# Two attention layers on one core: 32 units written out instead of loops, two residual buffers, biases of q and k added by the evictions

**Profile.** The page is one execution under the profiler, slowest core; times in us unless marked ns, Lnnn a source line. Parts: engine busy times, 40 slices in busy tenths (PEclk is TensorE's granted clock), DMA queues, the critical chain, the costliest instruction groups (busy, mean ns, idle before and its releaser), DMA issues.

```text
span 1416.7 us, 29865 instructions
## 1 busy us (share of the span) xinstructions
PE 1322.8 (93%) x7562; PEld 587.7 (41%) x7562; DVE 1087.3 (77%) x3013; ACT 1152.2 (81%) x2142; POOL 1153.9 (81%) x798
## 2 busy tenths in 40 slices
PE   4899999999999999999999899999999999999974
PEld 1334444444434444444444344444444444444322
DVE  4877888888878788888888877777877777777741
ACT  2388888888878788888889789898998989998850
POOL 4188798989989899899999888788887878898770
PEclk9899999999999999999999999999999999999997
DMA  6222232342332332232333143333233333322111
GB/s 178 75 61 78 61 98 77 96 105 77 77 94 82 91 105 82 73 94 84 91 106 101 42 123 93 96 105 90 79 89 95 83 91 104 105 77 65 58 46 61
DMA packets 104593, 123.62 MB, mean 87 GB/s; under 512 B 20512, under 2 KB 70688, under 8 KB 104480
## 3 DMA queue, kind: packets, MB, share of 16 engines
q1 hardware_dynamic: 104480, 122.47, 31.9%
HBM read 54.01 MB, written 17.30 MB: 50 GB/s over the span
## 4 chain that ended last, share of the span: by engine, by line
PE 74%; issue 8%; DVE 5%; ACT 5%; POOL 4%; DMA 1%; SPq 1%; DVEq 0%; ACTq 0%; POOLq 0%
PE pv L900 15%; PE score_k L876 14%; PE score_q L886 13%; PE work L936 10%; PE work L951 5%; PE score_k L875 5%; PE work L967 4%; PE work L913 4%; ACT prob L630 3%; PE work L920 2%; POOL half_sum L508 2%; DVE unused L689 1%; POOL prob_sum L512 1%; DVE x_res L742 1%; PE work L959 1%
## 5 line engine op out<-in xcount | busy, mean ns | idle before, releaser
L689 DVE CUSTOM_DVE_ANT_0 unused<-score_q,mask_q 128x512 bf16<-128x512 f32 x1024 | 683.9, 685 | 244.8 <-PE score_q L886 215.1
L630 ACT ACTIVATE prob<-score_k 128x512 f32<-128x512 f32 x1024 | 582.8, 590 | 127.2 <-PE score_k L876 126.1
L508 POOL TENSOR_TENSOR half_sum<-prob 128x1024 f32<-128x1024 f32 x252 | 600.8, 2384 | 61.9 <-ACT prob L630 39.7
L512 POOL TENSOR_TENSOR prob_sum<-half_sum 128x512 f32<-128x512 f32 x252 | 337.2, 1338 | 107.1 <-PE work L913 89.8
L876 PE MATMUL score_k<-stack 97*128 97x512 f16 x1024 | 392.6, 384 | 17.1 <-ACT score_k L605 12.8
L886 PE MATMUL score_q<-stack 96*128 96x512 f16 x1024 | 392.7, 384 | 16.9 <-DVE row_max L689 15.4
L605 ACT ACTIVATE score_k<-mask_k 128x512 f32<-128x512 bf16 x589 | 351.6, 600 | 17.7
L900 PE MATMUL pv<-prob,v 128*32 128x512 f32 x2048 | 253.3, 614 | 2.8 <-DVE x_res L720 2.8
L876 PEld LDWEIGHTS score_k<-stack 97*128 97x128 f16 x1024 | 99.6, 97 | 212.3 <-issue 99.3
L875 PE MATMUL score_k<-mask_k,ident_b 128*128 128x512 bf16 x435 | 165.8, 381 | 2.8 <-ACT prob L630 2.6
L886 PEld LDWEIGHTS score_q<-stack 96*128 96x128 f16 x1024 | 100.9, 98 | 130.1 <-DVE row_max L689 47.3
(11 more groups left out here) (90 smaller groups left out, 1366.6 us busy)
## 6 DMA issues: line engine op xcount, KB each, us to landing
stack<-qk_parts SPq DMA_DIRECT2D x384, 128.0 KB, 2.4
x_in<-x SPq DMA_DIRECT2D x32, 512.0 KB, 5.9
recip<-recip_rows SPq DMA_DIRECT2D x64, 256.0 KB
x_res<-x SPq DMA_DIRECT2D x32, 512.0 KB, 3.9
x<-x_res SPq DMA_DIRECT2D x16, 512.0 KB, 3.0
out<-x_res SPq DMA_DIRECT2D x16, 512.0 KB, 3.2
prob<-w_qkv SPq DMA_DIRECT2D x2, 768.0 KB, 7.2
prob<-adj SPq DMA_DIRECT2D x1, 1024.0 KB, 7.7
```

Source lines behind the costliest of these rows:

```text
L508: pool.tensor_tensor(half_sum[:], prob[:, h, 0:2, :], prob[:, h, 2:4, :], ALU.add).then_inc(half_done, 1)
L512: pool.tensor_tensor(prob_sum[:, h, :], half_sum[:, 0, :], half_sum[:, 1, :], ALU.add).then_inc(sum_done, 1)
L630: nc.scalar.activation(prob[:, s, q, :], score_k[(4 * s + q) % K_BANKS][:], ACT.Exp, scale=1.0 / ROOT).then_inc(prob_done, 1)
L689: nc.vector.tensor_tensor_reduce(out=unused[:, q % 2, :], in0=score_q[q % 2][:], in1=mask_q[:, q, :], scale=1.0, scalar=-3.0e38, op0=ALU.a ...
```

**Starting point.**

| what | value |
|---|---|
| time, median of 3 runs (lowest to highest) | 1419.09 us (1417.48 to 1419.35) |
| the profiled execution: time, span | 1418.46 us, 1416.7 us |
| TensorE busy, share of the span | 1322.8 us, 93% |
| VectorE busy | 1087.3 us, 77% |
| ScalarE busy | 1152.2 us, 81% |
| GpSimd busy | 1153.9 us, 81% |
| mean granted clock of TensorE | 0.980 |
| 160 to 600 us (layer 0, looped): TensorE, GpSimd busy | 425.98, 397.39 of 440 us |
| 600 to 690 us (layer 0, written out): TensorE, GpSimd busy | 88.11, 84.05 of 90 us |
| 690 to 1200 us (mostly layer 1): TensorE, ScalarE busy | 494.01, 453.37 of 510 us |
| starts of 512-column matmuls back to back (394.62, 394.84 us) | 0.22 us apart |
| TensorE waited for: scores by query for row maxima | 15.4 us in 21 waits |
| transposes for the projection's eviction | 9.1 us in 14 waits |
| a bias matmul for VectorE's bias rows, in the opening | 3.7 us in 1 wait |

**Computes.**

```python
def layernorm(x): m, v = mean(x), var(x); return (x - m) / sqrt(v + 1e-5)

# layer 0
h = maximum(layernorm(x), 0)
q, k, v = split(h @ w_qkv)                          # 8 heads of 32, no biases
p = softmax(where(adj == 0, -inf, (q @ k.T) / sqrt(32)))
o = concat(p @ v) @ w_proj + b_proj
x = x + o + layernorm(o) * gamma + beta
# layer 1
h = maximum(layernorm(x), 0)
q, k, v = h @ Wq + bq, h @ Wk + bk, h @ Wv + bv
p = softmax((q @ k.T) / sqrt(32) + (1 - adj) * -1e9)
x = x + concat(p @ v) @ Wo + bo
```

**Change tried.** The loops and the register counters go, and every step is written out for each engine. `x_res` becomes two buffers with a semaphore each. The biases of q and k come in as one column per tile and are added by the two evictions of a projection tile (ScalarE's and VectorE's) instead of by one more matmul with rows of ones; the weights' scale is 16 instead of 256 and is left in q and k, where the exponential's scale and the negated maximum take it out. The tables of places and the patterns of `LAID_BY` are new: TensorE lays 15 masks of a layer-0 unit (16 before) and 11 of a layer-1 unit (10 before). The special places for unit 17's step go.

```diff
@@ -38,50 +38,50 @@
 PAIRS = HEADS // 2
 QK_TILES = 4
 STACK = 3 * HEAD
-W_SCALE = 256.0
+W_SCALE = 16.0
+S_SCALE = W_SCALE * W_SCALE
 ROOT = float(HEAD) ** 0.5
-MASKED = -1.0e9 * ROOT
+MASKED = -1.0e9 * ROOT * S_SCALE
 EPS = 1e-5
-CONSTS = 16 * 15
-QK_AT = ((2, 2), (2, 3), (3, 0), (3, 1), (3, 3), (4, 1), (4, 2), (4, 3))
+CONSTS = 16 * 9
+QK_AT = ((2, 2), (2, 3), (3, 0), (3, 2), (3, 3), (4, 1), (4, 2), (4, 3))
 QK_HIGH_AT = ((3, 0), (3, 3), (4, 1), (5, 0))
-QK_LOW_AT = ((3, 1), (4, 0), (4, 2), (5, 1))
+QK_LOW_AT = ((3, 0), (4, 0), (4, 2), (5, 1))
 V_AT = ((5, 0), (5, 2), (5, 3), (6, 0))
 ODD_PV_AT = ((0, 1), (1, 0))
-EVEN_PV_AT = ((5, 1), (6, 1))
+EVEN_PV_AT = ((5, 1), (6, 2))
 SUMS_AT = (2, 0)
-OUT_AT = ((6, 3), (7, 1), (7, 2), (7, 3))
-CENTRE_AT = ((6, 2), (7, 1), (7, 1), (7, 2))
-UNIT_AT = ((6, 1), (6, 1), (6, 2), (6, 2))
-LAST_UNIT_AT = ((4, 2), (4, 2), (4, 3), (4, 3))
-SCALE_AT = ((6, 1), (6, 3))
+OUT_AT = ((6, 3), (7, 0), (7, 2), (7, 3))
+CENTRE_AT = ((6, 2), (7, 0), (7, 3), (7, 3))
+UNIT_AT = ((6, 0), (6, 0), (6, 0), (6, 0))
+SCALE_AT = ((6, 1), (6, 2))
 FINISH_AT = ((7, 0), (7, 2))
 ODD_EVICT_AT = (3, 0)
 EVEN_EVICT_AT = (7, 1)
-V_EVICT_AT = ((5, 2), (6, 0))
+V_EVICT_AT = ((6, 0), (6, 1))
 SUMS_EVICT_AT = (2, 0)
 PROJECTION_AT = (7, 2)
 TURN_AT = ((0, 0), (1, 2))
 TURN_HIGH_AT = ((0, 1), (1, 2))
-TURN_LOW_AT = ((0, 1), (1, 2))
-ODD_MAX_AT = (0, 3)
-ODD_NEGATE_AT = (1, 0)
-EVEN_MAX_AT = (6, 1)
+TURN_LOW_AT = ((0, 1), (1, 3))
+ODD_MAX_AT = (0, 2)
+ODD_NEGATE_AT = (0, 2)
+EVEN_MAX_AT = (6, 2)
 EVEN_NEGATE_AT = (6, 2)
-RECIPROCALS_AT = (3, 1)
+RECIPROCALS_AT = (3, 2)
 NORMALISE_AT = ((5, 1), (6, 0))
 STATS_AT = ((2, 2), (2, 2))
 MOMENTS_AT = (3, 3)
-RESULT_STATS_AT = ((0, 2), (0, 3))
-RESULT_MOMENTS_AT = (1, 2)
+RESULT_STATS_AT = ((0, 2), (1, 2))
+RESULT_MOMENTS_AT = (1, 3)
 V_BY_VECTOR = (0, 0)
 PV_BY_VECTOR = (0, 0)
-SUMS_BY_VECTOR = (0, 1)
+SUMS_BY_VECTOR = (1, 1)
 K_BANKS = 3
-LAID_BY = ('TSSSTSSSTSTSSTTSTTSSTTSTSSSTTTTT', 'SSSTSSSTSSSTSTSSTTSTSSSTSSSTSSST', 'SSSTTTTTTTTTTTTTTTTTTTTTTTTTTTTT')
-POOL_CONSTS = 10
+LAID_BY = ('TSSSTSSSSTSTTSSTTSTSSSTSSTSTTTTT', 'SSSTSSSSSSTTSSTSTSTTSSSTSSTSSSTT', 'SSSTTTTTTTTTTTTTTTTTTTTTTTTTTTTT')
+POOL_CONSTS = 9
 STACK_DMAS = 3 * 16
...
@@ -93,38 +93,37 @@
 class Step:
-    def __init__(self, c, i=None, layers=None):
-        self.c, self.i, self.layers = c, i, layers
+    def __init__(self, c):
+        self.c = c
     def has(self, d):
-        return self.i is not None or 0 <= self.c + d < UNITS
+        return 0 <= self.c + d < UNITS
     def layer(self, d):
-        return self.layers if self.i is not None else (self.c + d) // BATCH
+        return (self.c + d) // BATCH
     def parity(self, d):
         return (self.c + d) % 2
     def count(self, per_unit, d, extra=0):
-        least = per_unit * (self.c + d) + extra
-        return least if self.i is None else self.i * (2 * per_unit) + least
+        return per_unit * (self.c + d) + extra
     def next(self):
-        return Step(self.c + 1, self.i, self.layers)
+        return Step(self.c + 1)
     def unit(self, d):
-        return self.c + d if self.i is None else self.i * 2 + (self.c + d)
+        return self.c + d
 def by_vector(t, h):
-    return t.i is None and t.c == UNITS - 1 and h >= 4
+    return t.c == UNITS - 1 and h >= 4
 def pattern(t):
-    return LAID_BY[2 if t.i is None and t.c == UNITS - 1 else t.layer(0)]
+    return LAID_BY[2 if t.c == UNITS - 1 else t.layer(0)]
 def laid_by(t, n):
@@ -148,24 +147,13 @@
 def need(engine, semaphore, value):
-    if not isinstance(value, int) or value > 0:
+    if value > 0:
         engine.wait_ge(semaphore, value)
-def run_steps(engine, step, change=14):
-
-
-    for t in range(-1, 2):
-        step(Step(t))
-    with engine.Fori(1, change // 2) as i:
-        step(Step(0, i, 0))
-        step(Step(1, i, 0))
-    for t in range(change, 18):
-        step(Step(t))
-    with engine.Fori(9, 14) as i:
-        step(Step(0, i, 1))
-        step(Step(1, i, 1))
-    for t in range(28, UNITS + 1):
+def run_steps(step):
+
+    for t in range(-1, UNITS + 1):
         step(Step(t))
...
-        bias_high = sb("bias_high", [2 * HEAD, QK_TILES * PARTS], F16)
-        bias_rows = sb("bias_rows", [PARTS, QK_TILES * PARTS], F16)
-        ones_h = sb("ones_h", [PARTS, TOKENS], F16)
+        bias_in = sb("bias_in", [PARTS, QK_TILES], F32)
+        bias_qk = sb("bias_qk", [PARTS, QK_TILES], F32)
         ones_f = sb("ones_f", [PARTS, PARTS], F32)
...
         heads_odd = sb("heads_odd", [PARTS, TOKENS], F32)
-        x_res = sb("x_res", [PARTS, TILES, DIM], F32)
+        x_res = [sb(f"x_res{n}", [PARTS, TILES, DIM], F32) for n in range(2)]
...
@@ -391,16 +377,17 @@
             def load_residual(t):
-                need(sp, stored, t.count(16, -1))
+                n = t.parity(-1)
+                need(sp, stored[n], 16 * (t.unit(-1) // 2))
                 b = t.unit(-1) - BATCH * t.layer(-1)
                 src = x1 if t.layer(-1) else x
-                sp.dma_start(x_res[:], tokens(src, b)).then_inc(res_loaded, 16)
+                sp.dma_start(x_res[n][:], tokens(src, b)).then_inc(res_loaded[n], 16)
             def store_result(t, d):
                 need(sp, result_done, t.count(1, d + 1))
                 b = t.unit(d) - BATCH * t.layer(d)
                 dst = out if t.layer(d) else x1
-                sp.dma_start(tokens(dst, b), x_res[:]).then_inc(stored, 16)
+                sp.dma_start(tokens(dst, b), x_res[t.parity(d)][:]).then_inc(stored[t.parity(d)], 16)
             def step(t):
                 if t.has(3):
...
+                if t.has(-1) and t.layer(-1):
                     load_residual(t)
                 if t.has(-1):
                     turn_sums(t)
-                change = t.has(-1) and t.layer(-1) and t.layer(-2) == 0
-                if change:
-
-                    store_result(t, -2)
-                    load_residual(t)
                 if t.has(2):
                     need(sp, qk_lo_done, t.count(4, 3))
...
@@ -520,11 +496,12 @@
             def bias_residual(t, d):
-                need(pool, res_loaded, t.count(16, d + 1))
+                n = t.parity(d)
+                need(pool, res_loaded[n], 16 * (t.unit(d) // 2 + 1))
                 for k in range(2):
+                    tiles = x_res[n][:, 2 * k:2 * k + 2, :]
                     add = twice(bias_o[1] if t.layer(d) else beta_b)
-                    pool.tensor_tensor(x_res[:, 2 * k:2 * k + 2, :], x_res[:, 2 * k:2 * k + 2, :], add,
-                                       ALU.add).then_inc(res_biased, 1)
+                    pool.tensor_tensor(tiles, tiles, add, ALU.add).then_inc(res_biased, 1)
             def step(t):
                 for s in range(SLOTS):
...
+                if t.layer(2):
+                    op = nc.scalar.activation(high(m), work[m % 2][:], ACT.Identity, bias=bias_qk[:, m:m + 1])
+                else:
+                    op = nc.scalar.activation(high(m), work[m % 2][:], ACT.Copy)
+                op.then_inc(qk_hi_done, 1)
             def unit_of(t, n):
...
         @block.vector
         def _(dve):
-
-            tiles_asked = dve.alloc_register("tiles_asked")
-            dve.reg_mov(tiles_asked, 0)
             def split_weights(n):
@@ -683,9 +662,8 @@
                     need(dve, max_turned, t.count(2, 0, s // 4 + 1))
-                dve.reg_add(tiles_asked, tiles_asked, 1)
                 dve.wait_ge(mask_made, 1)
-                dve.wait_ge(score_q_ready, tiles_asked)
+                need(dve, score_q_ready, t.count(32, 1, 4 * s + q + 1))
                 nc.vector.tensor_tensor_reduce(out=unused[:, q % 2, :], in0=score_q[q % 2][:], in1=mask_q[:, q, :],
                                                scale=1.0, scalar=-3.0e38, op0=ALU.add, op1=ALU.max,
...
                 need(dve, max_placed[1 - g], t.count(16, d, 16 * g))
-                nc.vector.tensor_scalar(neg_max[:], work[0][0:4 * TILES, 0:PARTS], -1.0, None,
+                nc.vector.tensor_scalar(neg_max[:], work[0][0:4 * TILES, 0:PARTS], -1.0 / S_SCALE, None,
                                         ALU.mult).then_inc(neg_max_done, 1)
...
-                    nc.vector.scalar_tensor_tensor(low(m), work[m % 2][:], 1.0 / W_SCALE, high(m),
-                                                   ALU.mult, ALU.subtract).then_inc(qk_lo_done, 1)
+                    bias = bias_qk[:, m:m + 1] if t.layer(2) else 0.0
+                    nc.vector.scalar_tensor_tensor(low(m), work[m % 2][:], bias, high(m),
+                                                   ALU.add, ALU.subtract).then_inc(qk_lo_done, 1)
                 if at == NORMALISE_AT[0] and t.has(-1):
                     normalise(t, -1, 0)
                 if at == STATS_AT[0] and t.has(3):
...
                     normalise(t, -1, 1)
-                last = t.i is None and t.c == BATCH + 1
-                places = ((4, 3), (5, 0), (5, 1), (5, 2)) if last else SCALE_AT + FINISH_AT
-                for k, place in enumerate(places):
...
```

(83 more changed lines are left out.)

**After the run.** Run time went down by 2.2%.

The kernel after takes 1386.76 us (median of 4 runs, 1386.29 to 1389.61) where the kernel before took 1418.28 us beside it (4 runs, 1417.33 to 1419.35). The ratio is 0.9783, with a 95% interval of 0.9769 to 0.9798: 31.5 us less. The profiled execution has a span of 1385.0 us; that of before had 1416.7 us.

A forecast was written before the change was run, and what follows sets the result against it. TensorE was taken as the limit in the middle of both layers. From 1419 us, 14 (biases), 22 (loops) and 3 (waits and opening) came off and 4 went back: 1384 us, between 1369 and 1402.

The forecast's parts named there:

- 22 us to the loops: Iteration ends in both layers: six at 2.5 us in layer 0 and five at 1.4 us in layer 1, 22 us saved.
- The rival of the prediction: Code run once is fetched all the way; each of 22 formerly looped units stalls 1.9 us: 1426 us; slower given 0.05.
- The bias matmuls: Layer 1, q and k: 64 matmuls of 0.22 us leave TensorE's queue, saving 14 us.
- The buffers: Second residual buffer frees a load that TensorE rarely waits for; counted as nothing.
- about 3 us from shorter waits and the opening: Transposes' waits for the projection's eviction change with new places; opening loses two VectorE bias operations: 3 us saved together.
- The mask exchange: TensorE's mask matmuls per unit go 16 to 15 in layer 0, 10 to 11 in layer 1; claimed to cancel.
- The give-back of 4 us: GpSimd (93% in layer 0) and ScalarE (89% in layer 1) give back 4 us as the units shorten.

**Why the prediction was right.**

**The main cause is VectorE's loop.** The kernel before looped over pairs of units (a unit is one graph in one layer, 32 in all; its step is the time in which its scores are made). At each jump back to the loop's start VectorE issued nothing for 2.8 to 3.5 us. Its row maximum came late, and TensorE, which is the limit, stood still: 1.44 to 1.51 us at a time in layer 0, 0.56 to 0.97 us in layer 1. Writing out the steps of VectorE alone, and of no other engine, took the kernel from a span of 1416.7 to 1395.7 us; writing out all five took it to 1399.0 us. Of the 31.5 us by which the last unit starts earlier, VectorE's loop accounts for 19.7 (18.1 by the kernel with all engines written out). VectorE's waits in the kernel before, over the whole run:

```profile
DVE unused L689 <- PE score_q L886: 215.1, 365, 1.9
DVE unused L689 <- issue: 27.6, 11, 3.5
```

The prediction charged 22 us to the loops, from the difference between looped and written-out units. That was the right row to read, but it counted one end too many in each loop: six of 2.5 us and five of 1.4. Nine of the eleven rows of "issue" are the gaps, five in layer 0 and four in layer 1; the other two are 0.2 us or less. With the prediction's own prices, 5 x 2.5 + 4 x 1.4 is 18.1 us; the kernel with all engines written out measured 18.1, in its steps 13.5 of layer 0 and 4.7 of layer 1.

**Part of that cost is the clock.** Behind three of the five layer-0 gaps TensorE's granted clock is at half, 1.2 GHz instead of 2.4. The windows of the kernel before, a gap and the stretch just behind it (busy us and count of PE, PEld, DVE, ACT, POOL, then PEclk, DMA share, GB/s):

```profile
390.00:396.00 6.00, 4.55 (x29) 1.50 (x30) 3.20 (x9) 3.53 (x7) 5.63 (x4) 1.00 0.58 198
396.40:399.80 3.40, 3.40 (x18) 0.70 (x17) 2.70 (x9) 1.29 (x3) 3.24 (x3) 0.50 0.80 211
```

A step with a gap and full clock behind it took 42.9 us, with low clock 44.4, without either 41.05. So the stop costs 1.8 to 1.9 us and the clock 1.5 us more, three times. In layer 1, where TensorE's stop was short, no low clock followed, and a gap cost 1.0 to 1.4 us. With VectorE's loop gone these low stretches are gone too.

**What VectorE did in the gap.** The profile shows no wait, only that the engine issued nothing. The gap comes between two iterations and nowhere else: none where a loop is entered, and none where its last iteration ends. VectorE's timeline at the jump back (first two lines) and at the same place of the order behind the last iteration of layer 0:

```profile
390.38 0.69 DVE L729 TENSOR_TENSOR proj<-work,bias_o 128x512 f32<-128x512 f32 x1
393.86 0.69 DVE L689 CUSTOM_DVE_ANT_0 unused<-score_q,mask_q 128x512 bf16<-128x512 f32 x1 [2.80 <-issue]
...
646.75 0.69 DVE L729 TENSOR_TENSOR proj<-work,bias_o 128x512 f32<-128x512 f32 x1
647.35 0.68 DVE L689 CUSTOM_DVE_ANT_0 unused<-score_q,mask_q 128x512 bf16<-128x512 f32 x1
```

So it is the jump that costs, and not work with registers that every iteration does, the first and the last too. In each of the nine gaps the kernel fetches code: one packet starts 0.7 us after the gap opens in layer 0, 1.0 to 1.5 us after in layer 1. From 306 to 312 us, around the gap of 307.1 to 309.9 us, the DMA queues show

```profile
q14 instruction: 2, 0.02, 0.7%
```

With VectorE alone written out no packets come in step with the loops any more (13 instead of 23 from 215 to 600 us). The Trainium skill ("Runtime: NRT & Kernel Launch", section "Instruction fetch mechanics") says that a taken branch whose target lies outside the two code pages at hand must fetch the target page first, and that straight code is fetched ahead. The trace agrees in kind: the gaps stand at the jumps that are taken, and VectorE's idle issue fell from 27.6 to 0.6 us although the page's totals for instruction fetches grew from 1.16 MB (0.70 and 0.46) to 1.59 MB (0.61 and 0.98). That the fetch fills the whole gap remains an inference: the packet of the gap at 307.1 us took 0.3 us, and no run varied the length of the loop's body. The rival of the prediction, that code run once would stall all the way, is out: the steps written out are 41.1 and 40.28 us, every one like its neighbour. ScalarE, GpSimd and TensorE looped too, and none of them shows "issue" idle time of over 0.3 us at a jump; why VectorE's loop alone costs was not tested.

**The bias matmuls: right in kind, too large by a third.** The prediction took 64 places of 0.22 us in TensorE's queue, 14 us. With 64 matmuls of zeros put back, the last unit starts 10.6 us later. In the middle of layer 1 all four of a step count (40.49 against 39.65 us); in the four steps about the change of layers, where TensorE waits for other engines anyway, 3.5 us of queue were worth 0.9. The step that failed was to multiply by all 16 steps instead of those that follow TensorE's queue.

**The buffers: the prediction gave them nothing, and they go with about 5 us.** The profile before had the sign of it: one wait of TensorE for a mask of 4.9 us. The kernel before did the last work on unit 15's result early in unit 17's step; ScalarE reached it before GpSimd had its input ready, stood 4.55 us, and laid no masks. TensorE stopped for 4.87 us, and its granted clock read 0.50 for 6.8 us, beginning within the stop:

```profile
798.50 1.09 ACT L588 ACTIVATE proj<-proj,o_shift,o_rstd 128x256 f32<-128x256 f32 x2 [4.55 <-POOL o_shift L519]
800.76 0.61 PE L876 MATMUL score_k<-stack 97*128 97x512 f16 x1 [4.87 <-ACT score_k L605]
799.20:806.00 6.80, 5.24 (x20) 1.01 (x21) 5.78 (x9) 5.71 (x12) 6.49 (x7) 0.50 0.01 2
```

Putting these places back into the kernel after, which keeps its two buffers, brought a 5.48 us stop, the low clock, and a last unit that starts 5.0 us later. So the gain is that of the places; that the single buffer had forced them is read from the code. The prediction looked at whether the loads were waited for, and not at the odd places that go with the single buffer.

**The new tables: the prediction expected about 3 us from shorter waits and the opening; they bring none.** With all the old tables put back the kernel takes 1385.74 us, ratio 0.9766 (0.975 to 0.9782) against 0.9783 (0.9769 to 0.9798). The transposes' wait for the projection's eviction grew from 9.1 to 12.3 us. The new tables do not carry the gain, and were not needed for it. The opening is 1.2 us shorter, within its scatter of 2.0 us. The mask exchange was rightly put at zero: with the old patterns alone the kernel takes 1384.34 us, ratio 0.9756 (0.9739 to 0.9772).

**The give-back of 4 us**, put down to GpSimd and ScalarE, was in truth smaller pieces. With the old tables the four places freed in a layer-1 step shorten it by 0.63 us instead of 0.84 to 0.88; the new layer-0 steps are 0.13 us longer than those of the old order written out. TensorE's short waits for ScalarE's masks remain in layer 1 (4.2 us in 14 waits from 800 to 1300 us), with no large one.

**The sum.** Kernels that lead from before to after account for the 31.5 us by which the last unit starts earlier. Writing out all steps brings 18.1. Then the biases in the evictions, the second buffer and the common places in unit 17's step bring 14.5 together: 1.6 in the opening, 4.1 in unit 17's step and 8.8 elsewhere. Then the new tables lose 1.1. The prediction had 35 us. Its main term was the right one, but that the total came within 3 us is in part luck: the loops were put 4 us too high, the biases 3 and the tables with the opening 3; the places that went with the buffers were put 5 us too low, and the 2 us that are left over are the give-back put too high.

**What to carry to other kernels.**

At each jump back of a loop, look at every engine's "issue" idle time, and price it where the limiting engine waits for it. Count the jumps, which are one fewer than the iterations. One engine's loop can carry the whole cost, and that engine alone can be written out. A saving on the limiting engine is to be counted only in the steps that its queue sets. And when a second buffer is added, look for the places that the single one had forced on others; their stall may be worth more than the loads.

**What the runs showed of the hardware.**

A stop of TensorE of about 1.4 us can cost over twice its length (a step of 44.4 us instead of 41.05): from 1.5 to 1.8 us behind the end of three of the layer-0 stops the granted clock read 0.50 for 3.4 us, and a matmul group that takes 1.92 us (pv, 16 matmuls) took 3.31 us. The five stops of the kernel before were alike (1.44 to 1.51 us), yet only three brought it, so the same code has steps of 42.9 and of 44.4 us. Taking the loop off VectorE made all of them 41.0.

A two-input VectorE operation on tiles in SBUF takes anything from its shortest time up to several times that in the same kernel: the multiplication by gamma took 668 to 2631 ns in the kernel after. What sets it is how much is left of a large GpSimd operation that is under way. GpSimd's and VectorE's lines, first in the kernel after, then in the kernel before:

```profile
625.43 2.35 POOL L484 TENSOR_TENSOR half_sum<-prob 128x1024 f32<-128x1024 f32 x1
625.71 2.62 DVE L713 TENSOR_TENSOR proj<-proj,gamma_b 128x512 f32<-128x512 f32 x1
...
638.09 2.35 POOL L508 TENSOR_TENSOR half_sum<-prob 128x1024 f32<-128x1024 f32 x1
639.79 1.20 DVE L735 TENSOR_TENSOR proj<-proj,gamma_b 128x512 f32<-128x512 f32 x1
```

Both times VectorE's operation ends about 0.55 us behind GpSimd's; it took 0.68 us beside a GpSimd operation of 128x4. The Trainium skill ("SBUF — State Buffer", section "SBUF: two separate sides") says that a VectorE operation with two SBUF inputs and a GpSimd operation that reads SBUF lock one shared pair of ports against each other, each for its whole instruction. The trace agrees for the large operations. The order of work decides the price: with all the old tables in the kernel after, the mean is 956 ns instead of 1599. VectorE is not the limit here, and the kernel takes the same time.
